# Graph and expert network: softmax factor moved into ScalarE's mask, heads summed on GpSimd, second residual moved from VectorE

### What is the reference?

```python
h = relu(sage_conv(x, src, dst, Wl0, bl0, Wr0))
h = relu(sage_conv(h, src, dst, Wl1, bl1, Wr1))
x = x + h                                   # the second residual in the kernel (x1)
# experts, on layernorm(x)
q = x @ w_q * (1.0 / sqrt(1.0 + BN_EPS))    # 8 heads, 2 x 32
sim = einsum('pbnhd,hkpd->pbnhk', queries, keys)
v0, i0 = top_k(sim[0], 16)
v1, i1 = top_k(sim[1], 16)
all_scores = v0[..., :, None] + i0[..., None, :]      # 16 x 16 per head
scores, pk_indices = top_k(all_scores, 16)
h = einsum('bnd,bnhkd->bnhk', q, weight_down[pk_indices])
h = gelu(h) * softmax(scores)
out = einsum('bnhk,bnhkd->bnd', h, weight_up[pk_indices])
```

### Which lines change?

The factor one over the sum of the exponentials was put on diagonal matrices on ScalarE, and 16 products multiplied each head by its diagonal and added the heads. Now ScalarE multiplies the factor into the mask, head by head; GpSimd adds the heads (eight to two for the upper rows, eight to four for the lower), and 6 products with the identity bring them back. The reduce and the reciprocal stand one place after the first top stage instead of after the third. The ReLU of the second SAGE layer goes to ScalarE, its residual to GpSimd, the normalised rows to ScalarE; the moments stay on VectorE, after the fifth top stage instead of the sixth. In the GELU the square and the addition after tanh go to ScalarE. TensorE does the products back after the transposed rows of tile t instead of before the next sum.

```diff
@@ -50,8 +50,8 @@
 DHEAD = 64
 LN_EPS = 1e-5
 BN_SCALE = float(1.0 / (1.0 + 1e-5) ** 0.5)
-REPLACED = -1.5 * 2.0 ** 125
-MASK_SCALE = -(2.0 ** -125)
+REPLACED = -1.5 * 2.0 ** 120
+MASK_SCALE = -(2.0 ** -120)
 HALF_EXACT = 2047
 SUM_BANKS = (3, 4, 1, 5, 0, 6, 7, 5, 0, 6)
 EARLY = 7
...
@@ -737,25 +741,33 @@
                                         z16[0:ROWS, :, 0:1].broadcast_to([ROWS, HEADS, TOPK]), ALU.subtract
                                         ).then_inc(p_shift, 1)
 
+            def left_sum(t):
+
+                g.wait_ge(p_weight, 2 * t + 2 + FREE)
+                nc.gpsimd.tensor_tensor(left[0:ROWS, 0:4, 0:HALF], left[0:ROWS, 0:4, 0:HALF], left[0:ROWS, 4:8, 0:HALF],
+                                        ALU.add).then_inc(p_lsum, 1)
+                g.wait_ge(p_lsum, 2 * t + 1)
+                nc.gpsimd.tensor_tensor(left[0:ROWS, 0:2, 0:HALF], left[0:ROWS, 0:2, 0:HALF], left[0:ROWS, 2:4, 0:HALF],
+                                        ALU.add).then_inc(p_lsum, 1)
+
+            def tail_sum(t):
+
+                g.wait_ge(p_tail, 2 * t + 2)
+                nc.gpsimd.tensor_tensor(tail[0:ROWS, 0:4, :], tail[0:ROWS, 0:4, :], tail[0:ROWS, 4:8, :],
+                                        ALU.add).then_inc(p_tsum, 1)
+
             def gelu_tile(t):
 
-                g.wait_ge(f_hidT, t + 1 + FREE)
-                nc.gpsimd.tensor_tensor(gt1[:, :], hidT[:, :], hidT[:, :], ALU.mult).then_inc(g_pool, 1)
-                g.wait_ge(g_pool, 4 * t + 1)
+                g.wait_ge(g_act, 3 * t + 1)
                 g.nop(nofuse=True)
-                nc.gpsimd.tensor_scalar(gt1[:, :], gt1[:, :], GELU_A, 1.0, ALU.mult, ALU.add).then_inc(g_pool, 1)
-                g.wait_ge(g_pool, 4 * t + 2)
+                nc.gpsimd.tensor_scalar(gt1[:, :], gt1[:, :], 1.0, None, ALU.add).then_inc(g_pool, 1)
+                g.wait_ge(g_pool, 2 * t + 1)
                 nc.gpsimd.tensor_tensor(gt1[:, :], gt1[:, :], hidT[:, :], ALU.mult).then_inc(g_pool, 1)
-
-            def gelu_half(t):
-                g.wait_ge(g_tanh, t + 1)
-                g.nop(nofuse=True)
-                nc.gpsimd.tensor_scalar(gt1[:, :], gt1[:, :], 1.0, 0.5, ALU.add, ALU.mult).then_inc(g_pool, 1)
 
             def gelu_end(t):
                 if not first(t):
                     g.wait_ge(b_coef, t)
-                g.wait_ge(g_pool, 4 * t + 4)
+                g.wait_ge(g_act, 3 * t + 3)
                 nc.gpsimd.tensor_tensor(gelu[:, :], gt1[:, :], hidT[:, :], ALU.mult).then_inc(g_done, 1)
 
             def coefficients(t):
@@ -769,34 +781,57 @@
                 nc.gpsimd.tensor_tensor(xs[0:ROWS, ds(t, 1), :], xs[0:ROWS, ds(t, 1), :], ups[0:ROWS, :].unsqueeze(1),
                                         ALU.add).then_inc(x2_done, 1)
 
+            def x1_add(t):
+                g.wait_ge(x1_relu, t + 1)
+                g.wait_ge(x_again, 16 * t + 16)
+                nc.gpsimd.tensor_tensor(xs[0:ROWS, ds(t, 1), :], xs[0:ROWS, ds(t, 1), :], xres[0:ROWS, :].unsqueeze(1),
+                                        ALU.add).then_inc(x1_sum, 1)
+
+            def x1_scale(t):
+
+                g.wait_ge(x1_dve, 2 * t + 2)
+                g.nop(nofuse=True)
+                nc.gpsimd.tensor_scalar(rstd[0:ROWS, 0:1], mv[0:ROWS, 0, 1:2], LN_EPS, None, ALU.add).then_inc(x1_rstd, 1)
+                nc.gpsimd.tensor_scalar(rstd[0:ROWS, 1:2], mv[0:ROWS, 0, 0:1], -1.0, None, ALU.mult).then_inc(x1_rstd, 1)
+                g.wait_ge(x1_rstd, 4 * t + 2)
+                nc.gpsimd.tensor_tensor(rstd[0:ROWS, 0:1], rstd[0:ROWS, 0:1], nhalf[0:ROWS, 0:1], ALU.pow
+                                        ).then_inc(x1_rstd, 1)
+                g.wait_ge(x1_rstd, 4 * t + 3)
+                nc.gpsimd.tensor_tensor(rstd[0:ROWS, 1:2], rstd[0:ROWS, 1:2], rstd[0:ROWS, 0:1], ALU.mult
+                                        ).then_inc(x1_rstd, 1)
+
             def peer_step(t):
                 if there(t - 2):
                     pair_scores(t - 2, 0)
                     pair_scores(t - 2, 1)
+                if there(t - 3):
+                    coefficients(t - 3)
+                if there(t - 2):
                     gelu_end(t - 2)
                     if isinstance(t, int) and t == TILES:
                         own_counts(own_h, 0)
                     elif isinstance(t, int) and t == TILES + 1:
                         own_counts(own_l, 1)
                     shift(t - 2)
-                    chosen(t - 2, 0)
                 if there(t - 1):
                     gelu_tile(t - 1)
-                if there(t - 2):
-                    chosen(t - 2, 1)
                 if there(t - 3):
                     residual2(t - 3)
                 if there(t - 2):
+                    chosen(t - 2, 0)
                     lower_rows(t - 2, 0)
+                    chosen(t - 2, 1)
                     lower_rows(t - 2, 1)
-                if there(t - 1):
-                    gelu_half(t - 1)
+                if there(t):
+                    x1_add(t)
                 if there(t - 3):
                     norm_scale(t - 3, ln3_act, ln3_pool)
+                if there(t - 2):
+                    left_sum(t - 2)
                 if there(t):
-                    inv_std(2 * t, x1_dve, 3 * t + 3, x1_rstd, 0)
+                    x1_scale(t)
                 if there(t - 2):
-                    coefficients(t - 2)
+                    tail_sum(t - 2)
                 if there(t - 3):
                     norm_low(t - 3, xA, ln3_act, ln3_done)
 
@@ -940,14 +975,24 @@
                 act.wait_ge(g_done, t + FREE)
                 nc.scalar.copy(hidT[:, :], psHid).then_inc(f_hidT, 1)
 
+            def square(t):
+
+                act.wait_ge(f_hidT, t + 1 + FREE)
+                nc.scalar.activation(gt1[:, :], hidT[:, :], ACT.Square, scale=GELU_A ** 0.5).then_inc(g_act, 1)
+
             def tanh(t):
-                act.wait_ge(g_pool, 4 * t + 3)
-                nc.scalar.activation(gt1[:, :], gt1[:, :], ACT.Tanh, scale=GELU_C).then_inc(g_tanh, 1)
+
+                act.wait_ge(g_pool, 2 * t + 2)
+                nc.scalar.activation(gt1[:, :], gt1[:, :], ACT.Tanh, scale=GELU_C).then_inc(g_act, 1)
+                act.wait_ge(g_act, 3 * t + 2)
+                nc.scalar.activation(gt1[:, :], gt1[:, :], ACT.Identity, bias=ones_c[:, 0:1]).then_inc(g_act, 1)
 
             def exps(t, k):
 
                 hs = slice(4 * k, 4 * k + 4)
                 act.wait_ge(p_pick, picked(t, 0, k))
+                if not first(t):
+                    act.wait_ge(p_mask, 2 * t)
                 nc.scalar.mul(nz[0:ROWS, hs], z16[0:ROWS, hs, 0], -1.0).then_inc(p_nz, 1)
                 act.wait_ge(p_nz, 2 * t + k + 1)
                 act.wait_ge(p_pick, picked(t, 1, k))
@@ -956,30 +1001,42 @@
                                                 bias=nz[0:ROWS, h:h + 1])
                 last.then_inc(p_exp, 1)
 
+            def mask_scale(t):
+
+                act.wait_ge(p_rz, t + 1)
+                act.wait_ge(p_exp, 2 * t + 2 + FREE)
+                nc.scalar.mul(nz[0:ROWS, :], rz[0:ROWS, :], MASK_SCALE).then_inc(p_scale, 1)
+                nc.scalar.mul(zsum[0:ROWS, :], rz[0:ROWS, :], -0.5).then_inc(p_scale, 1)
+
             def mask(t, k):
 
-                hs = slice(4 * k, 4 * k + 4)
                 act.wait_ge(p_pick, picked(t, 3, k))
-                nc.scalar.activation(left[0:ROWS, hs, :], left[0:ROWS, hs, :], ACT.Relu, scale=MASK_SCALE,
-                                     bias=nhalf[0:ROWS, 0:1]).then_inc(p_mask, 1)
+                act.wait_ge(p_scale, 2 * t + 2)
+                for h in range(4 * k, 4 * k + 4):
+                    last = nc.scalar.activation(left[0:ROWS, h, :], left[0:ROWS, h, :], ACT.Relu,
+                                                scale=nz[0:ROWS, h:h + 1], bias=zsum[0:ROWS, h:h + 1])
+                last.then_inc(p_mask, 1)
 
             def chosen_exps(t):
                 act.wait_ge(p_shift, t + 1)
                 nc.scalar.activation(e16[0:ROWS, :, :], e16[0:ROWS, :, :], ACT.Exp).then_inc(p_e16, 1)
 
-            def diagonals(t):
-
-                act.wait_ge(p_rz, t + 1)
-                act.wait_ge(b_p, t + FREE)
+            def x1_positive(t):
+                act.wait_ge(s1_dense, t + 1 + FREE)
                 act.nop(nofuse=True)
-                for h in range(HEADS):
-                    last = nc.scalar.mul(diag[0:ROWS, h, :], ident[0:ROWS, 0:ROWS], rz[0:ROWS, h:h + 1])
-                last.then_inc(p_diag, 1)
+                nc.scalar.activation(xs[0:ROWS, ds(t, 1), :], psOut.unsqueeze(1), ACT.Relu).then_inc(x1_relu, 1)
+
+            def x1_rows(t):
+                act.wait_ge(x1_rstd, 4 * t + 4)
+                act.wait_ge(f_tr, t + FREE)
+                act.nop(nofuse=True)
+                nc.scalar.activation(row[0:ROWS, :].unsqueeze(1), xs[0:ROWS, ds(t, 1), :], ACT.Identity,
+                                     scale=rstd[0:ROWS, 0:1], bias=rstd[0:ROWS, 1:2]).then_inc(x1_norm, 1)
 
```

(90 more changed lines are left out.)

### Where does the old version spend its time?

How to read it: one execution, slowest core, us unless ns; L and a number is a source line. 1 busy time by engine, 2 the same in 40 slices (tenths; PEclk the granted TensorE clock), 3 DMA queues, 4 the chain that set the end, 5 groups by cost and what they waited for, 6 DMA issues and landing times.

```text
span 1045.5 us, 21562 instructions
## 1 busy us (share of the span) xinstructions
PE 977.2 (93%) x7340; PEld 703.7 (67%) x7340; DVE 666.5 (64%) x1954; ACT 452.5 (43%) x1034; POOL 212.4 (20%) x357
## 2 busy tenths in 40 slices
PE   4999998989999999878999799999999999999997
PEld 2555565756666677778787455457778777877775
DVE  7999562599999999970223444217567666666653
ACT  6444310145555555552211333226455544554552
POOL 3111000145666666871000000000000000000000
PEclk9999999999999999998999899999999999999999
DMA  5600100000000000400000153100000000000000
GB/s 140 167 2 1 59 3 1 12 11 13 10 10 10 10 10 10 154 5 3 1 3 1 41 129 66 33 1 1 11 0 10 10 10 10 0 10 10 10 0 20
DMA packets 23404, 26.29 MB, mean 25 GB/s; under 512 B 7751, under 2 KB 14151, under 8 KB 23345
## 3 DMA queue, kind: packets, MB, share of 16 engines
q1 hardware_dynamic: 23345, 25.48, 8.7%
HBM read 19.06 MB, written 2.56 MB: 21 GB/s over the span
## 4 chain that ended last, share of the span: by engine, by line
PE 60%; DVE 24%; issue 6%; ACT 6%; POOL 1%; DMA 1%; DVEq 1%; SPq 0%; ACTq 0%; POOLq 0%
PE ps L1763 10%; PE ps L2081 7%; PE ps L1989 7%; PE ps L2064 6%; DVE i L1387 5%; PE ps L1770 4%; PE ps L1783 4%; PE ps L2039 4%; DVE work L1417 4%; DVE v L1385 4%; PE ps L1659 3%; PE ps L2040 3%; DVE z L1415 3%; PE ps L1670 3%; DVE nmax L1552 3%
## 5 line engine op out<-in xcount | busy, mean ns | idle before, releaser
L1094 ACT ACTIVATE adj<-ps,nmax 125x226 f32<-125x226 f32 (+3 forms) x160 | 123.7, 778 | 143.4 <-DVE nmax L1552 74.6
L1552 DVE TENSOR_REDUCE nmax<-ps 125x1 f32<-125x1250 f32 x80 | 115.7, 1446 | 32.0 <-PE ps L2040 31.0
L2064 PEld LDWEIGHTS ps<-ident,adj 125*125 125x125 f32 x800 | 118.4, 187 | 17.7 <-issue 0.8
L2064 PE MATMUL ps<-ident,adj 125*125 125x125 f32 x800 | 128.0, 274 | 0.7 <-DVE wC L1568 0.3
L1763 PE MATMUL ps<-wD,colB 128*125 128x512 f32 x200 | 91.2, 598 | 6.1 <-ACT regB L1109 4.4
L815 POOL COPY adj<-rinv 125x512 f32<-125x512 f32 x10 | 6.2, 616 | 440.3 <-DVE rinv L1590 440.3
L2039 PE MATMUL ps<-adj,regA 128*125 128x512 f16 (+2 forms) x240 | 85.7, 357 | 1.3 <-ACT adj L1094 1.2
L2040 PE MATMUL ps<-adj,regA 128*125 128x512 f16 (+2 forms) x240 | 81.1, 338 | 0.0
L1763 PEld LDWEIGHTS ps<-wD,colB 128*125 128x125 f32 x200 | 36.1, 188 | 49.3 <-issue 43.1
L1387 DVE FIND_INDEX8 i<-v,work 125x8 uint32<-125x256 f32 x160 | 64.0, 418 | 0.0
L1385 DVE MAX8 v<-work 125x8 f32<-125x256 f32 x160 | 55.3, 411 | 10.6 <-ACT work L935 10.6
(11 more groups left out here) (267 smaller groups left out, 2114.6 us busy)
## 6 DMA issues: line engine op xcount, KB each, us to landing
xres<-in_x SPq DMA_DIRECT2D x10, 250.0 KB
out_x<-adj SPq DMA_DIRECT2D x10, 250.0 KB
adj<-adj SPq DMA_DIRECT2D x8, 208.5 KB, 4.0
regA<-in_x SPq DMA_DIRECT2D x1, 1500.0 KB
wA<-in_Wl0T SPq DMA_DIRECT2D x1, 1024.0 KB, 12.6
wB<-in_Wr0T SPq DMA_DIRECT2D x1, 1024.0 KB, 18.4
wC<-in_Wl1T SPq DMA_DIRECT2D x1, 1024.0 KB, 16.2
wD<-in_Wr1T SPq DMA_DIRECT2D x1, 1024.0 KB, 18.7
```

Source lines behind the costliest of these rows:

```text
L1094: nc.scalar.activation(probs[h % 2][:, lo:hi], psScore(h % 2)[:, lo:hi], ACT.Exp, bias=nmax[0:ROWS, h:h + 1], accum_out=psum_p[0:ROWS, i, ...
L1552: nc.vector.tensor_reduce(nmax[0:ROWS, h:h + 1], psScore(h % 2), X, ALU.max, negate=True).then_inc(a_max, 1)
L2064: last = tr(psTP[bank][:, ROWS * (k - lo):ROWS * (k - lo + 1)], probs[h % 2][:, ROWS * k:ROWS * (k + 1)], idr)
```

### How fast was the old version?

| what | value |
|---|---|
| median of 3 runs | 1046.65 us (1046.23 to 1047.23) |
| the profiled execution's own time | 1048.37 us |
| its span | 1045.5 us, mean granted clock 0.987 |
| busy over the span | PE 93%, DVE 64%, ACT 43%, POOL 20% |
| 230 to 430 us, the steady steps | PE 190.17, DVE 192.69, ACT 108.45, POOL 120.99 us busy |
| second residual, DVE L1355, one | 0.68 us |
| normalised rows, DVE L1368, one | 0.53 us |
| products back, PE L1840, one step | 3.84 us |
| diagonals, ACT L976, one step | 2.43 us |
| mask, ACT L963, half of the heads | 0.74 us |

### Did it help?

Run time went up by 2.5%.

The changed kernel takes 1072.8 us (median of 4 runs, 1071.7 to 1077.1) against 1046.9 us: ratio 1.025, interval 1.0235 to 1.027. It is slower by 26 us, five times the loss forecast and outside the range.

The account below looks back on a forecast made before the run. The prediction took VectorE to set the pace in the experts stage, with steps of about 27.1 us. It summed 1046.65 + 4 (eight full steps) + 1 (first two steps) = 1051.6 us, range 1045.5 to 1057.5.

Parts of the forecast that it names:

- VectorE saves 1.25 us a step and waits 1.75 for the moments, 0.5 slower: Experts stage, steady steps: the residual's new chain outweighs VectorE's saved work, some 4 us over eight full steps.
- The estimates of the ReLU and the addition: Second SAGE layer's residual chain: ReLU on ScalarE 0.6 us, addition on GpSimd 1.27 us.
- TensorE's own ring: TensorE's loop per step, rstd behind GpSimd's additions and rows behind ScalarE: 27.3 us, hiding TensorE's saving.
- the saving of 2.4 us: TensorE, experts stage: 10 of 16 products go, about 2.4 of 3.84 us a step.
- The first two steps cost 1 us: Start of the experts stage: the first two steps have a longer chain, some 1 us together.
- The drain is about even: End of the pipeline, as it runs dry: about the same time as before the change.
- work on an engine with room: ScalarE, experts stage: gains about 1.2 us of work a step, for which it has room.
- The strongest rival of the forecast: VectorE's moments wait under 0.5 us, its saving stays, 0.75 us a step: 1041 us; chance of faster 0.14.

### Why the loss was forecast and its size was missed

**The main cause.** The change replaced a short path that TensorE could wait out under other work by a long one that it can't. From the SAGE rows of a tile to the transposition of its normalised rows there are now 8.1 us over ScalarE, GpSimd, VectorE, GpSimd and ScalarE, with GpSimd's sum over the heads in the middle; before, the normalised rows were there 5.3 us after the SAGE rows. And the products back, 16 in 3.8 us, that used to stand in this gap were cut to 6 and moved behind it, since their operands now come later. TensorE idles 3.7 us a step, runs part of the next products at 1.2 GHz, and a step takes 29.6 us instead of 27.1. With what it costs while the pipeline runs dry, this is 19 of the 26 us. The other 7 come from the part that only moves the softmax factor into the mask and GELU work to ScalarE. The measured kernels part the loss:

| kernel | time, us | above "only mask and GELU changed" |
|---|---|---|
| kernel before | 1046.9 | |
| only mask and GELU changed | 1053.8 | 0 |
| and heads summed by GpSimd, 6 products back | 1058.5 | +4.7 |
| and residual off VectorE (16 products back) | 1060.5 | +6.7 |
| both, the change | 1072.8 | +19.0 |
| both, TensorE's idle time filled with products | 1065.5 | +11.7 |

The two parts cost 4.7 and 6.7 us singly, 11.4 in sum, and 19.0 together. The 7.6 us above the sum are near what the filling gives back, 7.3, but each of these times is known to two or three microseconds only, and the closeness of two such differences proves little. The traces say more. In the six steps from the bias product of the fourth tile to that of the tenth the parts cost 0.2 and 2.3 us singly and 10.2 together, and the filling gives back 8.3 of it there. With the idle time filled, the mean clock of 140 us of these steps was 1.00, without it 0.91, and the steps 28.1 and 29.6 us. The path from the SAGE rows to the transposition took 8.1 us in both kernels; what shrank is the rest of the step, from 20.9 to 22.4 us down to 20.0. So in the steady steps the excess is the granted clock. Idle time alone would not do it: with only the residual back on VectorE TensorE still waited 2.3 us a step and its clock was 0.96, and the steps were as long as those of the kernel with only mask and GELU changed, 27.9 us, since there VectorE set the pace. This is the pattern that the Trainium skill describes in "TensorE: Matmul & The Clock Gate", section "HAM oscillation — how this bites in real kernels": where a wait recurs between bursts of products, the clock's fall is paid anew in each round. The traces here agree: the loss of clock recurs from step to step (0.91 over 140 us), and it went (1.00) when the recurring wait was filled.

**VectorE saves 1.25 us a step and waits 1.75 for the moments, 0.5 slower: near, and in part by luck.** With the residual's move alone on the kernel before, VectorE waited 1.70 us a step for the addition and the step grew from 27.1 to 27.7 us. But there the moments began 6.9 us after the mean where 6.4 were forecast, and VectorE was ready for them after 5.2 instead of 4.65, as the reduce had not moved: two errors of half a microsecond that cancel. In the changed kernel VectorE was ready after 4.7 us, as forecast, and waited 3.1 us, and 2.0 with TensorE's idle time filled. The estimates of the ReLU and the addition held: they took 0.60 and 1.27 us.

**TensorE's own ring comes to 27.3 us a step: the step that failed.** The forecast had this ring, with rstd behind GpSimd's additions and the rows behind ScalarE, below the 27.6 us that VectorE's wait would give, so that TensorE would not set the pace. It measured 29.6 us, and the chain of the changed kernel runs through it: 8.1 us from the SAGE rows to the transposition, and 20.9 to 22.4 us of TensorE's work and short waits from there to the next SAGE rows. With the idle time filled, at full clock, that rest took 20.0 us, which makes the ring 28.1 us at most. The forecast gave only the total, so which of its terms was short by the 0.8 us stays open; the 1.5 us more are the clock, for which it had no term. The ring was seen, and so was that the saving of 2.4 us would vanish in it. What was not asked is what TensorE does in the gap. Idle time there was not neutral: it made the products behind it slower (4.8 to 5.0 us in four of six steady steps for the query products, which took 3.74 in the other two).

**The first two steps cost 1 us: too small.** The fourth tile's bias product came 3.2 us later; with the residual's move alone it came 3.5 later, with only the mask and the GELU changed 2.4. That nothing else hides the longer paths while the pipeline fills is the likely reason; no run separates it.

**The drain is about even: wrong, it cost 6.6 us.** Behind the bias product of the tenth tile TensorE waits for its operands in three places, each time longer than before. The first wait is for the tenth tile's normalised rows, with no next sum left to do meanwhile. The transposition before, and then in the changed kernel:

```profile
425.82 0.65 PE L1633 MATMUL ps<-ident,row 125*128 125x125 f32 x4 [1.46 <-DVE row L1368]
```

```profile
446.52 1.10 PE L1677 MATMUL ps<-ident,row 125*128 125x125 f32 x4 [8.11 <-ACT row L1033]
```

The second is for the products back of the ninth tile (5.7 us, 0.6 before), the third for those of the tenth (7.0, 5.3 before). For the last tile the trace shows the reason: before, the mask did not need the softmax factor. There the products back began 4.3 us after the reciprocal. The trace of the kernel before:

```profile
464.62 0.20 DVE L1425 RECIPROCAL rz<-zsum 125x8 f32<-125x8 f32 x1
464.94 2.43 ACT L976 ACTIVATE diag<-ident,rz 125x125 f32<-125x125 f32 x8 [0.20 <-DVE rz L1425]
...
466.65 2.07 POOL L726 TENSOR_TENSOR work<-work 125x512 f32<-125x512 f32 x2
...
468.94 5.25 PE L1840 MATMUL ps<-diag,work 125*128 125x125 f32 x32 [5.26 <-issue]
```

And that of the changed kernel at the same tile:

```profile
484.23 0.20 DVE L1473 RECIPROCAL rz<-zsum 125x8 f32<-125x8 f32 x1
485.68 0.59 ACT L1044 COPY ups<-ps 125x512 f32<-125x512 f32 x1 [2.13 <-PE ps L1892]
...
486.57 3.24 ACT L1016 ACTIVATE work<-work,zsum,nz 125x136 f32<-125x136 f32 x8
...
494.10 1.26 POOL L747 TENSOR_TENSOR work<-work 125x512 f32<-125x512 f32 x1
...
495.44 0.73 POOL L750 TENSOR_TENSOR work<-work 125x256 f32<-125x256 f32 x1
496.12 1.26 POOL L756 TENSOR_TENSOR work<-work 125x512 f32<-125x512 f32 x1
...
497.49 2.89 PE L1883 MATMUL ps<-ident,work 125*128 125x125 f32 x12 [6.99 <-issue]
```

Now it is 13.3 us: ScalarE first waits for a copy that stands ahead, then come the mask with the factor in it, the multiplications, and three additions, all one after another. The products are 2.4 us shorter and begin 8.9 us later after the reciprocal. With TensorE adding the heads again, the part behind the tenth tile's bias product was 0.7 us longer than before instead of 6.6; with the residual back on VectorE and the sums kept it was 3.1 us longer; with both undone it was 1.1 us shorter. So the sums on GpSimd are most of it. The mean granted clock of this part was 0.97 against 0.98 before; how much of the 6.6 us that makes was not tried.

**Not in the forecast at all: the order on ScalarE and the earlier reduce.** With only the mask and the GELU changed the kernel was 7 us slower: 2.4 us up to the fourth tile and 0.8 us a step. Against the 0.8 stand 0.7 us of two new waits of VectorE, for the exponentials (0.25) and for the copy of the similarities (0.47). The forecast had this as work on an engine with room; their place in ScalarE's stream is on VectorE's path. Which of the two orders would be enough to undo was not tried. TensorE also waited 0.8 us a step for the weights in this kernel, which it did not before.

The strongest rival of the forecast, that VectorE waits under 0.5 us for the moments and gains, did not come: it waited 1.7 us or more in the steady steps of every kernel with the residual off VectorE, and 3.1 us in the changed one, where TensorE itself comes late.

### What carries over to other kernels?

Where two engines are both near full, work taken off one is a gain only if what replaces it is no longer than the time that the other has to fill; count the path in handovers, each behind whatever its engine has in front of it (here 8.1 us for work of 4.8 us), and set it against the work that covers it. Before cutting products out of TensorE's stream, ask what they were covering: where TensorE sets the pace, a recurring gap costs twice, once as waiting and once as half clock behind it, and products for nobody in the gap made this kernel 7.3 us faster. Where another engine sets it, a gap can be free: 2.3 us a step were, with the residual on VectorE. Two parts that cost little singly can cost much more together, so measure them singly and together.

### What did the runs show of the hardware?

- VectorE's normalisation of a 125x512 block (TENSOR_SCALAR, two operations) took 1.37 us where GpSimd's addition of SBUF operands had begun 0.18 us earlier, and 0.53 us in the steady steps of the kernel before, where GpSimd's next operation began 0.23 us later than it. The Trainium skill has this in "SBUF — State Buffer", section "Who interferes with whom": `tensor_scalar` can take the port pair that VectorE shares with GpSimd, and of the two engines' instructions the one that issues first holds it to its end while the other is blocked. The trace agrees: the addition ended at 349.68 us, the normalisation 0.29 us later at 349.97.
- Splitting TensorE's wait of 3.7 us a step into two of 2.2 and 1.3 us did not save the clock: the mean over 140 us was 0.90 against 0.91, and the step grew from 29.6 to 30.6 us.
- GpSimd took 0.87 us to add 1 to a 128x250 tile, in all ten executions, while adding 1 and multiplying by 0.5 in one instruction on the same tile took 0.41 us before. Why the form with one operation is slower was not tried.
